# A state-space block and a feed-forward block in one kernel: where projections, down pieces and gate pieces stand in the order of work

## What was changed

In the slots, conv block 1 goes from slot 7 to 8, and the down pieces 0, 1 and 2 from slots 11, 16 and 20 to 10, 18 and 21. Slots 10 and 18 are those in which the first `yd` of chunks 1 and 2 stands, so these two down pieces now run right ahead of it. In the tail, ScalarE does the tanh of gate block z0 ahead of those of u4 and u5, and VectorE does block 0 of y and z0 ahead of u4 and u5. The tail's order on TensorE is as before.

```diff
-FILL_SSD = {1: ("DT", 0), 2: ("X", 0), 4: ("GU", 0), 7: ("X", 1), 9: ("GU", 1), 11: ("DN", 0),
-            12: ("X", 2), 14: ("GU", 2), 16: ("DN", 1), 17: ("X", 3), 19: ("GU", 3), 20: ("DN", 2), 22: ("X", 4),
+FILL_SSD = {1: ("DT", 0), 2: ("X", 0), 4: ("GU", 0), 8: ("X", 1), 9: ("GU", 1), 10: ("DN", 0),
+            12: ("X", 2), 14: ("GU", 2), 17: ("X", 3), 18: ("DN", 1), 19: ("GU", 3), 21: ("DN", 2), 22: ("X", 4),
             24: ("GU", 4), 26: ("DN", 3), 27: ("X", 5), 29: ("GU", 5), 31: ("DN", 4)}
...
-ACT_TAIL = [("GT", 6), ("DD", 0), ("CT", 4), ("CT", 5), ("ZT", 0), ("CT", 0), ("GT", 7), ("SQ", 0),
+ACT_TAIL = [("GT", 6), ("DD", 0), ("ZT", 0), ("CT", 4), ("CT", 5), ("CT", 0), ("GT", 7), ("SQ", 0),
...
-DVE_TAIL = [("GM", 6), ("YS", 0), ("C", 4), ("Y", 0), ("C", 5), ("Z", 0), ("C", 0), ("Y", 1), ("GM", 7),
+DVE_TAIL = [("GM", 6), ("YS", 0), ("Y", 0), ("Z", 0), ("C", 4), ("C", 5), ("C", 0), ("Y", 1), ("GM", 7),
```

## What the kernel has to compute

```python
xn = layernorm(x)                               # x: (2, 2048, 256)
x + mamba(xn) + ffn(xn)

# ffn: the three weights are splines of few control points
gate, up = xn @ gate_w.T, xn @ up_w.T           # 256 -> 1024 each
ffn = (silu(gate) * up) @ down_w.T              # 1024 -> 256

# mamba: 32 heads of 16, state 128
gate, hBC, dt = split(xn @ in_proj_w.T)         # 512, 768, 32
hBC = silu(causal_conv4(hBC)); xs, B, C = split(hBC)
dt = clip(softplus(dt + dt_bias), 0, 100)
# y[l] = sum over s <= l of (C[l].B[s]) exp(sum of A dt over s+1..l) dt[s] xs[s]
# in chunks, with a state carried from chunk to chunk
y = (y + D * xs) * silu(gate)
mamba = rmsnorm(y) * norm_w @ out_proj_w.T      # 512 -> 256
```

## Where the time went without the edit

| | |
|---|---|
| time, median of 3 runs | 873.55 us (870.5 to 873.84) |
| the profiled execution's own time | 868.14 us |
| its span | 866.4 us |
| mean granted TensorE clock | 0.989 of full speed |
| PE (TensorE) busy | 784.4 us, 91% |
| DVE (VectorE) busy | 628.0 us, 72% |
| ACT (ScalarE) busy | 533.1 us, 62% |
| POOL (GpSimd) busy | 297.6 us, 34% |
| chain that ended last, by engine | PE 65%, DVE 14%, ACT 9%, issue 6%, DMA 3% |

### One profiled run, no edit

One profiled execution on the slowest core, in us unless ns is written; L12 is line 12 of the kernel. 1 busy time (PEld: TensorE's weight loads), 2 busy tenths in 40 slices (PEclk: granted clock), 3 DMA queues, 4 the chain that ended last, 5 costly groups with the idle time before them and its releaser, 6 DMA issues.

```text
span 866.4 us, 14498 instructions
## 1 busy us (share of the span) xinstructions
PE 784.4 (91%) x5307; PEld 546.3 (63%) x5369; DVE 628.0 (72%) x975; ACT 533.1 (62%) x1029; POOL 297.6 (34%) x329
## 2 busy tenths in 40 slices
PE   0969989999999999999999999999999999999775
PEld 0458865668566775668566775667566775667334
DVE  7536647877778768777778768777878768767665
ACT  0456358753977468754877468754877458754782
POOL 4352124512443134512443034512453035412442
PEclk9989999999999999999999999999999999999998
DMA  4162300030201220030201220030201310040100
GB/s 155 49 214 75 46 25 2 8 56 4 75 4 31 33 73 1 9 55 5 74 3 29 36 73 2 9 55 4 74 3 26 41 50 1 9 55 5 50 1 24
DMA packets 33526, 33.42 MB, mean 39 GB/s; under 512 B 11312, under 2 KB 28464, under 8 KB 33072
## 3 DMA queue, kind: packets, MB, share of 16 engines
q1 hardware_dynamic: 33456, 32.50, 16.3%
HBM read 23.81 MB, written 8.68 MB: 37 GB/s over the span
## 4 chain that ended last, share of the span: by engine, by line
PE 65%; DVE 14%; ACT 9%; issue 6%; DMA 3%; POOL 2%; another core or an unknown queue 1%; SPq 0%; DVEq 0%; ACTq 0%; POOLq 0%
PE ps L558 26%; PE ps L580 17%; PE ps L618 7%; PE ps L599 4%; DVE lm L385 3%; ACT lm L923 3%; PE ps L762 3%; PE ps L754 2%; ACT lm L925 2%; DVE acc L1096 2%; DMA spline_w<-wv 1%; PE ps L626 1%; DVE y L1084 1%; DVE res L1201 1%
## 5 line engine op out<-in xcount | busy, mean ns | idle before, releaser
L385 DVE TENSOR_TENSOR lm<-lm,gm 128x512 f32<-128x512 f32 x200 | 157.8, 792 | 88.4 <-ACT lm L925 88.2
L923 ACT ACTIVATE lm<-ps 128x512 f32<-128x512 f32 x256 | 151.4, 592 | 101.4 <-PE ps L599 63.0
L925 ACT ACTIVATE lm<-lm 128x512 f32<-128x512 f32 x256 | 161.6, 631 | 8.0
L618 PE MATMUL ps<-lm,xpad 128*32 128x128 f32 x2048 | 107.9, 285 | 26.0 <-DVE y L1084 15.1
L1096 DVE SCALAR_TENSOR_TENSOR acc<-pre,cw,acc 128x512 f32<-128x512 f32 x144 | 119.7, 831 | 15.1 <-ACT halo L876 15.0
L580 PE MATMUL ps<-wdn,inter 128*128 128x256 f32 x512 | 121.7, 380 | 0.7
L558 PE MATMUL ps<-xnt_h,wgu_h 128*128 128x512 f32 x256 | 111.2, 434 | 10.6 <-DVE gz L1140 10.6
L385 POOL TENSOR_TENSOR lm<-lm,gm 128x512 f32<-128x512 f32 x56 | 75.5, 1348 | 129.1 <-ACT lm L925 128.8
L618 PEld LDWEIGHTS ps<-lm,xpad 128*32 128x32 f32 x2048 | 41.3, 108 | 106.7 <-issue 78.3
L832 ACT ACTIVATE th<-ps 128x512 f32<-128x512 f32 x96 | 56.9, 592 | 83.2 <-PE ps L558 79.9
L580 PEld LDWEIGHTS ps<-wdn,inter 128*128 128x128 f32 x512 | 96.3, 190 | 13.7 <-issue 1.4
(11 more groups left out here) (177 smaller groups left out, 1283.5 us busy)
## 6 DMA issues: line engine op xcount, KB each, us to landing
e_sb<-e_rows SPq DMA_DIRECT2D x64, 128.0 KB, 5.0
xin<-in_hidden_states SPq DMA_DIRECT2D x16, 256.0 KB, 3.9
res<-in_hidden_states SPq DMA_DIRECT2D x16, 256.0 KB, 3.0
out<-res SPq DMA_DIRECT2D x16, 256.0 KB, 2.5
spline_w<-wv SPq DMA_DIRECT2D x3, 1032.0 KB, 8.9
segl<-a_parts SPq DMA_DIRECT2D x96, 8.0 KB
segr<-a_parts SPq DMA_DIRECT2D x96, 8.0 KB
raw_in<-in_in_proj_w SPq DMA_DIRECT2D x1, 1376.0 KB, 6.9
```

The lines of the kernel that those rows point to most:

```text
L385: return eng.tensor_tensor(slot, slot, gm[:, k // G, :].unsqueeze(1).broadcast_to([P, 4, P]), ALU.mult)
L618: last = nc.tensor.matmul(py[32 * j:32 * j + 32, (g // 2) * P:(g // 2 + 1) * P], xpad[:, q % 2, head(g, j), :], lm[:, k % 4, j * P:(j + 1) ...
L923: nc.scalar.activation(slot, pseg[k % 2][:], ACT.Relu).then_inc(sm["seg_read"], 1)
L925: nc.scalar.activation(slot, slot, ACT.Exp, scale=-1.0).then_inc(sm["l_ready"], 1)
```

## A guess before measuring

TensorE, busy 91% of the span, sets the end by its idle time. About 10 us (tail) plus 3 (17 of other waits less 12 to 15 new), less noise, gave 12 us saved: 862 us, range 851 to 871.

## Timing with the edit

The edit cost 2.6% of the run time.

| | before | after |
|---|---|---|
| time, median of 6 runs | 870.45 us (868.6 to 873.84) | 891.98 us (889.84 to 898.43) |
| ratio, 95% interval | | 1.0263 (1.0230 to 1.0296), slower |
| span of the profiled execution | 866.4 us | 896.7 us (its time is 898.43) |
| mean granted TensorE clock | 0.989 | 0.959 (0.959 to 0.971 over the six runs) |

A forecast was written before the change was run, and what follows sets the result against it.

The forecast's parts named there:

- The tail: Piece 7's up projection waits 10.6 us in all for z0's VectorE step; nearly all should go, 9 to 10 us.
- Down pieces in front of the first yd: Chunks 1 and 2: first yd's wait for the previous chunk's sum, about 12 of 15.1 us, is covered.
- Conv block 1's own wait: Conv block 1's wait on TensorE for the gate step, 5.1 us, goes.
- What the move costs: Slot 7: TensorE idles about 1.5 us more, block 1's ScalarE work 1.5 us later; 12 to 15 us new waits.
- The prediction's worst case: Late ScalarE work in slots 8 to 12 costs another 2 us per pass, 14 in all: about 876 us.

## Afterwards

### Why the prediction was wrong

The main cause is the move of conv block 1 (a projection of six matmuls and the work behind it) from slot 7 to slot 8 of each pass. Made alone it took the kernel from 873.54 to 902.44 us (ratio 1.0377, interval 1.0328 to 1.0427). Taken out of the change, it left 860.56 us (ratio 0.9893), where the whole change took 891.98 us. It costs about 31 us there. By the traces the seventh pass ended at 791.6 us with block 1 in slot 7, at 808.1 with block 1 in slot 8 and six extra matmuls in the idle gap, and at 822.7 in the changed kernel. So the cost has two parts of like size:

- Waiting. Slot 7's transposes cannot start before VectorE's state update, at 17.68 us into the pass with either order. Conv block 1's 1.67 us on TensorE used to lie inside that time, and now lies behind it. TensorE stands idle 2.19 us in each of seven passes, and block 1's ScalarE work and all that queues behind it come later. With the move made alone this shows as new waits of 5.9 us of the state matmul, and as 13.2 us of waits for the decay matrices `lm` instead of 4.0. With the clock kept up, a pass was 2.15 us longer than with block 1 in slot 7, 15 us in seven.
- The clock. Right behind the stretch in which TensorE was busy 1.44 of 3.40 us, the granted clock fell from full speed, 2.4 GHz, to its other level, 1.2 GHz, a mean of 0.64 and 0.86 in two windows, and matmuls took 0.63 us instead of 0.40. Six extra matmuls in the idle gap alone, used by nobody, left one fall in seven passes where there had been eleven, and brought 891.98 down to 877.81 us; the waits for `lm` (10.1 us) stayed, and those of the state matmul (6.8 us and then 5.9) nearly so.

Point by point:

**The tail.** The prediction was that z0's gate step, put ahead of those of conv blocks u4 and u5, frees the up projection of piece 7 and saves 9 to 10 us. It was right: with the tails alone a pass fell from 97.79 to 96.40 us, about 10 us in seven, and the time was 863.61 us against 873.54. In the changed kernel the tail fell from 23.0 to 21.5 us on TensorE.

**Down pieces in front of the first yd.** `yd`, the product with a decay matrix, waited in chunks 1 and 2 for the sum of the chunk before. The prediction counted about 12 us for covering these 14 waits with down pieces. The waits did go, 15.1 us to 3.5, but the time didn't come: with tails and down pieces changed and block 1 in slot 7 a pass took 96.67 us, and with the tails alone 96.40. (The medians, 860.56 and 863.61 us, stand the other way round because of the last stretch, 66.9 and 72.6 us in the profiled executions.) Behind slots 11 and 16, which had lost their down pieces, projections now waited for gate steps (11.6 us in all against 5.1) and `yd` for `lm` (9.1 against 4.2). This was the second step that failed: a wait was counted as gained because other work could cover it, without asking what the same work had been covering where it came from.

**Conv block 1's own wait.** The prediction counted 5.1 us of waiting for a gate step as gained. That was true only by name. The 0.75 us in slot 7 became 2.19 us at the transposes one place further on.

**What the move costs.** This step failed by size and decided the sign. The prediction saw that slot 7's transposes wait for VectorE whatever TensorE does, and took 12 to 15 us for all new waits; less the 5.1 us of block 1's own wait, 7 to 10 us for the move. It measured about 31 us. The 1.5 us of extra idle time in slot 7 came out (2.19 against 0.75), but with the late work behind it waiting cost some 15 us net, and nothing was put down for the clock, about as much again. The prediction's worst case, a further 14 us and 876 us in all, had the right place, the late ScalarE work behind slot 7, and still lacked the clock's share. A kernel slower by over 0.5% was given a chance of 0.05.

The granted clock was 1.00 in every full pass of the kernel before, and the prediction put nothing down for it in the changed one. In the Trainium skill, "TensorE: Matmul & The Clock Gate", section "A second HAM failure mode: psum-queue depth-cycling", short idle times of TensorE that recur between groups of matmuls make its clock swing between its two levels. The trace agrees: with no wait of TensorE above 2.20 us within its seven passes, the clock fell eleven times.

What stays open is when the clock falls. In the changed kernel it fell behind the gap of slot 7 in all seven passes, and in four of them a second time, behind waits of 0.72 to 0.84 us in slots 12 and 13; such a pass took 101.9 us instead of 100.2. With the gap filled, one fall in the first pass was all that was left, although those waits stayed in each pass. But neither fall needs the other. With conv block 1's move made alone, the same gap of 2.2 us was followed by full clock in five of seven passes, and the clock fell in slot 13 all the same, behind waits of 1.17 and 0.84 us. What decides it was not isolated; how the 31 us divide into waiting and clock is shown for the changed kernel alone.

The last stretch, the scan of the last super-tile, is the same program everywhere. Up to its matmuls on the sums of squares it took 58.7 us before and 65.8 in the profiled execution after; the difference is part of the 30.3 us between the spans, and no claim is built on it.

### What to carry to other kernels

Before a piece of work is moved to cover a wait, look at what it covers in the slot that it leaves: if the next instruction there is fixed by another engine's chain, the piece was free in its old place and costs its length in the new one, and more where later work queues behind it. Read the granted clock behind the place that is thinned out as well, since a clock that falls charges every matmul behind it: here that doubled the loss, and the length of the wait alone did not tell whether it would. A changed order of a few independent steps is best tried by itself: here a gain of 10 us lay hidden under a loss of 31.

### What the runs showed of the hardware

- A wait of about 2.2 us, in a stretch of 3.40 us with TensorE busy for 1.44, was followed by half clock in each of the changed kernel's seven passes. A stretch of the same length in the kernel before, with 2.65 us busy, was not. The 512-column matmuls went from 0.40 to 0.63 us.
- The same gap does not always bring the clock down. With conv block 1's move made alone, a wait of 2.20 us in a stretch with 1.43 us busy was followed by a fall in the first two passes and by full clock in the other five.
- More work made the kernel faster: six unused matmuls in each of seven passes, 1.67 us long by the trace, took 14.2 us off the changed kernel's time.
- In the last stretch, with the scan alone and TensorE much idle, the mean granted clock was below full speed, and by different amounts: 0.91, 0.80 and 0.81 for one and the same program in the kernel before, after and with the tails alone, where it took 66.8, 74.0 and 72.6 us to the end of the span.
